# Adding the causal mask on VectorE inside the score pass instead of by a TensorE matmul

**Trace summary.** The page is one execution under the profiler, slowest core; times in us unless marked ns, Lnnn a source line. Parts: engine busy times, 40 slices in busy tenths (PEclk is TensorE's granted clock), DMA queues, the critical chain, the costliest instruction groups (busy, mean ns, idle before and its releaser), DMA issues.

```text
span 1635.0 us, 29307 instructions
## 1 busy us (share of the span) xinstructions
PE 1526.5 (93%) x9696; PEld 809.8 (50%) x9696; DVE 1049.0 (64%) x2107; ACT 701.0 (43%) x1434; POOL 277.3 (17%) x230
## 2 busy tenths in 40 slices
PE   6899999999999999997999999999999999988778
PEld 3444444444444444444555555555555555554434
DVE  6788663323333335657787787787778778887763
ACT  4445431211211222326566556565555656556300
POOL 1222200000000000012222222222222222321230
PEclk9999999999999999999999999999999999999879
DMA  6100010100100100000000000000000000000002
GB/s 221 39 20 0 20 39 20 38 19 19 38 19 19 35 16 17 16 17 17 17 3 15 16 16 16 16 16 0 16 16 16 16 16 16 1 17 1 7 27 77
DMA packets 11520, 39.81 MB, mean 24 GB/s; under 512 B 1616, under 2 KB 1616, under 8 KB 11472
## 3 DMA queue, kind: packets, MB, share of 16 engines
q1 hardware_dynamic: 11472, 39.17, 7.1%
HBM read 34.97 MB, written 4.19 MB: 24 GB/s over the span
## 4 chain that ended last, share of the span: by engine, by line
PE 42%; DVE 25%; issue 13%; ACT 9%; POOL 8%; DVEq 1%; DMA 0%; ACTq 0%; SPq 0%; POOLq 0%
PE bank L286 14%; PE bank L288 14%; PE bank L287 14%; POOL r_cos L1324 6%; DVE p_l L1094 4%; DVE bank L1079 4%; DVE r_sin L1070 3%; DVE r_sin L1069 3%; DVE r_cos L1068 3%; ACT p_h L764 3%; ACT p_e L755 2%; DVE x L951 2%; ACT pT L771 1%; DVE ao_l L1106 1%; POOL q_l L1327 1%
## 5 line engine op out<-in xcount | busy, mean ns | idle before, releaser
L286 PE MATMUL bank<-yT_h,w_h 128*128 (+1 forms) x1040 | 398.1, 383 | 14.4 <-DVE u L988 8.2
L287 PE MATMUL bank<-yT_l,w_h 128*128 (+1 forms) x1040 | 398.3, 383 | 0.0
L288 PE MATMUL bank<-yT_h,w_l 128*128 (+1 forms) x1040 | 398.3, 383 | 0.0
L1094 DVE SCALAR_TENSOR_TENSOR p_l<-p_e,sinv,p_h 128x512 f16<-128x512 f32 (+3 forms) x256 | 143.4, 619 | 88.8 <-ACT p_h L764 88.8
L1324 POOL TENSOR_TENSOR r_cos<-r_cos,r_sin 128x512 f32<-128x512 f32 x80 | 101.1, 1264 | 531.3 <-DVE r_sin L1070 531.3
L755 ACT ACTIVATE p_e<-bank,sneg 128x512 f32<-128x512 f32 (+3 forms) x256 | 132.0, 523 | 118.2 <-DVE bank L1079 118.2
L1038 DVE SCALAR_TENSOR_TENSOR gated<-bank,silu_g 128x512 f32<-128x512 f32 x64 | 44.2, 691 | 209.0 <-PE bank L288 208.6
L286 PEld LDWEIGHTS bank<-yT_h,w_h 128*128 (+1 forms) x1040 | 102.5, 99 | 135.2 <-issue 11.2
L722 ACT ACTIVATE silu_g<-bank 128x512 f32<-128x512 f32 x64 | 38.1, 595 | 295.3 <-PE bank L288 295.3
L288 PEld LDWEIGHTS bank<-yT_h,w_l 128*128 (+1 forms) x1040 | 102.6, 99 | 123.9 <-issue 4.2
L287 PEld LDWEIGHTS bank<-yT_l,w_h 128*128 (+1 forms) x1040 | 102.5, 99 | 112.1 <-issue 3.6
(11 more groups left out here) (130 smaller groups left out, 3006.1 us busy)
## 6 DMA issues: line engine op xcount, KB each, us to landing
stage<-w_in SPq DMA_DIRECT2D x21, 768.0 KB, 4.4
stage<-w_in SPq DMA_DIRECT2D x20, 640.0 KB, 3.9
out<-x SPq DMA_DIRECT2D x4, 1024.0 KB, 4.2
x<-x_in SPq DMA_DIRECT2D x3, 1024.0 KB, 9.4
x<-x_in SPq DMA_DIRECT2D x4, 256.0 KB, 3.6
rope_c<-rope_in SPq DMA_DIRECT2D x1, 256.0 KB, 9.8
rope_s<-rope_in SPq DMA_DIRECT2D x1, 256.0 KB, 9.5
stage<-w_in SPq DMA_DIRECT2D x1, 256.0 KB, 5.3
```

The lines of the kernel that those rows point to most:

```text
L286: nc.tensor.matmul(dst, ah, bh, start=first, stop=False)
L287: nc.tensor.matmul(dst, ah, bl, start=False, stop=False)
L288: return nc.tensor.matmul(dst, al, bh, start=False, stop=last)
L1094: nc.vector.scalar_tensor_tensor(out=p_l[:, s], in0=p_e[:, s], scalar=sinv[:, (h % 2) * NT + qb:(h % 2) * NT + qb + 1], in1=p_h[:, s], op0 ...
```

**Old kernel.**

| what | value |
|---|---|
| time, median of 3 runs | 1636.49 us (1636.06 to 1639.36) |
| profiled execution, span from first to last instruction | 1635.0 us |
| TensorE (PE) busy | 1526.5 us, 93% |
| VectorE (DVE) busy | 1049.0 us, 64% |
| ScalarE (ACT) busy | 701.0 us, 43% |
| GpSimd (POOL) busy | 277.3 us, 17% |
| attention, 731 to 1508 us: PE, DVE, ACT, POOL busy | 725.0, 616.2, 459.0, 192.7 us of 777 |
| mean granted TensorE clock | 0.981 of full speed |

**Computes.**

```python
scale = HEAD_DIM ** (-0.5)
scores = jnp.einsum('bqhd,bkhd->bhqk', xq, xk) * scale
causal_add = jnp.triu(jnp.full((S, S), MASK_NEG, dtype=jnp.float32), k=1)
scores = scores + causal_add[None, None]
probs = jax.nn.softmax(scores, axis=-1)
attn = jnp.einsum('bhqk,bkhd->bqhd', probs, xv).reshape(B, S, q_size)
return attn @ Wo
```

**Patch.** The fourth matmul of each score block goes, and the third of `mm3` closes the accumulation. The mask table in SBUF grows from 128 to 512 columns; its last 128 columns hold the triangle and the others zeros, so that its right-hand end fits each block. The VectorE instruction becomes a `tensor_tensor_reduce`: it adds the mask from SBUF to the scores in PSUM, scales by `-SCORE`, writes back, and reduces by minimum. The wait for each score tile is now made by `wait_alone`, which waits and then writes one column of a small scratch tile. That tile grows from 2 to 8 columns.

```diff
-        ones, pause = sb("ones", 1), sb("pause", 2)
+        ones, pause = sb("ones", 1), sb("pause", 8)
...
-        ident, causal = sb("ident", P, f16), sb("causal", P, bf16)
+        ident, causal = sb("ident", P, f16), sb("causal", L, bf16)
...
-                        mm3(bank[bk][:, at:at + n], q_h[:, qs], q_l[:, qs], k_h[:, 0:n], k_l[:, 0:n], True, False)
-
-                        i_ = nc.tensor.matmul(bank[bk][:, at + qb * P:at + n], ident[:, :], causal[:, :], start=False, stop=True)
+                        i_ = mm3(bank[bk][:, at:at + n], q_h[:, qs], q_l[:, qs], k_h[:, 0:n], k_l[:, 0:n], True, True)
                     i_.then_inc(s_ready, 1)
...
                 for i, (bk, parts) in enumerate(S_TILES):
-                    dve.wait_ge(s_ready, 3 * G + i + 1)
+                    wait_alone(s_ready, 3 * G + i + 1, 2 + 3 * (h % 2) + i)
                     for qb, at in parts:
                         s = bank[bk][:, at:at + (qb + 1) * P]
-                        nc.vector.tensor_scalar(s, s, -SCORE, None, ALU.mult, ALU.min, accum_out=sneg[:, o + qb:o + qb + 1]).then_inc(s_neg, 1)
+                        nc.vector.tensor_tensor_reduce(s, s, causal[:, L - (qb + 1) * P:L], -SCORE, 3.0e38, ALU.add, ALU.min,
+                                                       sneg[:, o + qb:o + qb + 1]).then_inc(s_neg, 1)
...
-    mask = np.triu(np.full((P, P), MASK_NEG, np.float32), 1).astype(ml_dtypes.bfloat16)
+    mask = np.triu(np.full((P, L), MASK_NEG, np.float32), 1 + L - P).astype(ml_dtypes.bfloat16)
```

**After the run.** About level: a run takes 0.17% more time than it did.

The change made the kernel a little slower: 1640.73 us against 1637.78 us, medians of 20 runs each. The ratio is 1.0017, 95% interval 1.0010 to 1.0024. Measured again on another occasion the ratio was 1.0013, interval 1.0004 to 1.0022. The 256 matmuls that went saved nothing.

A forecast was written before the change was run, and what follows sets the result against it. The prediction took TensorE as the busiest engine in attention, with no other far behind. From 1636.5 us it took off 10 for TensorE and added 5 for VectorE: 1631.5 us, range 1621 to 1648.

The forecast's parts named there:

- The step that failed: Attention, TensorE: mostly running without a gap, it gains 70% of the 14 us of removed mask matmuls, 10 us.
- The size of the work: Attention, TensorE: each removed mask matmul holds it 0.056 us, times 256, about 14 us.
- The cost of VectorE: Attention, VectorE: 11 us of memsets and up to 10 us from less overlap, about 5 us counted as lost.
- The equal durations that were expected: VectorE score pass, 512 columns: two-input instruction 682 ns against one-input 683 ns, so equal durations.
- The strongest way to the other side: VectorE score pass: successor starts 0.1 us later, 256 times, plus 11 less 14 us, about 1650 us; slower had chance 0.33.

**Why the prediction was wrong, and where it was right.**

The time lies inside the range that was given, but only because the range was wide: the forecast was faster by 5 us and the kernel became slower by about 3.

**The step that failed** took 70% of TensorE's 14 us as gained, 10 us, because TensorE "mostly runs without a gap" and is the busiest engine. The size of the work was right: the matmul held TensorE for 0.056 us, 0.9 us in each of the 16 units. But the gain on the path was zero. With the matmul alone left out and VectorE untouched, a unit of attention took 47.98 us, the same as before to a hundredth, and TensorE's gaps in it grew from 2.67 to 3.60 us. With two mask matmuls in place of one they shrank to 1.85 us and the unit grew by 0.08 us. The unit is set by a ring without TensorE: rotary products on VectorE, an add on GpSimd, rounding of the query and of the probabilities on ScalarE, the low half of the probabilities on VectorE, the next score pass. TensorE waits at a few places in a unit for what this ring delivers, and its 2.67 us of gaps are that waiting: work that is taken from it makes them longer. Its lead is not endless: with two mask matmuls a rotary product on VectorE had to wait for TensorE by 0.06 us, most of the 0.08. A share of busy time of 93% did not make it the limit. The Trainium skill (Perfetto Trace Analysis, Identifying the Most-Contended Engine) says that the busy share of TensorE's matmuls is not a good measure of how close a kernel is to its roofline, the most that the engine could do. What this trace shows is a neighbour of that: at 93%, TensorE was not even what set the pace, and 0.9 us of work in a unit could go or come for at most 0.08 us.

**The cost of VectorE was over-sized, on the right path.** The prediction put 11 us of memsets and up to 10 us of worse overlap in VectorE's order and counted 5 us of that as lost. With the new pass alone, the matmul kept, 15 units took 732.6 us against 731.4, so it costs about 1.2 us. The 59 ns of a memset do not add up on the ring: at the three passes of a unit that lie on it, the pass starts 0.61 us after the instruction before, where it was 0.60. At the other pass, behind a rotary product, it starts 0.82 us after it instead of 0.61, but there VectorE waits for GpSimd next, and that wait became shorter by 0.17 us. The equal durations that were expected nearly came about, 693 against 683 ns for 512 columns. That VectorE's added time does count was right. A product of 0.20 us ahead of each score pass lengthened the unit by 0.72 us and the kernel by about 13 us.

**The strongest way to the other side** had the right sign and the wrong size. It let the new instruction start its successor 0.1 us later, for 1650 us (its terms as written, 25.6 + 11 - 14, add up to 1659). The traces show 0.02 us for a whole pass on the ring.

**The main cause of the measured outcome:** the saved TensorE time became TensorE waiting, 1.0 us more in every unit of attention, so that no gain came. What is left in attention is a loss, VectorE's new pass on the ring, 0.07 us a unit. The 15 units between the first and the last record of one instruction went from 731.4 to 732.8 us, which is 1.3 us by the exact starts. This is the same in both profiles of the change (732.8 and 732.7 us) and both of the kernel before (731.4 twice).

**What stays open.** The medians differ by 2.2 to 3.0 us, the attention units by 1.3. The interval of the second comparison (1640.35 against 1638.12 us), 0.04 to 0.22%, holds 1.3 us; that of the first (1640.73 against 1637.78), 0.10 to 0.24% or 1.6 to 3.9 us, does not. With the matmul alone left out the kernel was 0.16% slower although its units took no longer. Part of such differences goes with the granted clock, of which each run has a mean: in that comparison 18 of 25 runs of the kernel before had 0.985 or more of full speed (median 1635.7 us, the other seven 1638.8), and only 6 of 30 runs of the three edited kernels (matmul away, new pass alone, two matmuls). Whether the edits lower the clock or chance did is not shown. The remainder lies outside these units, at the start or behind attention, where single executions differ by about as much. Two profiles of the unchanged program differ by 2.5 us before attention begins. From the last record of the instruction that marks the units to the end of the span they took 159.4 and 159.5 us, and both profiles of the change 157.7 us, less and not more. So these profiles do not show where the medians' remainder comes from. Of the 0.02 us that each pass on the ring lost, 0.008 us lie ahead of the pass, where its first memset stands, and 0.013 us between its first block and the second; no run has the pass without the memsets.

**What to carry to other kernels.**

Before counting work taken off an engine as gained, look at who releases the idle time of the other engines over one period of the loop. If they wait for each other in a ring and hardly ever for this engine, its gaps can take up all that is saved, however busy it looks. The same gaps take up added work only as far as its lead goes, here about 0.4 us at the tightest place that was seen. To test it, add or remove a little work on one engine and read the period between two records of the same instruction, which repeats to a hundredth of a microsecond where whole runs scatter by several microseconds.

**What the runs showed of the hardware.**

- A memset of one column on VectorE, recorded with 59 ns, came with a delay of 0.01 to 0.21 us, depending on its place (the pass behind it is a new instruction as well): behind a residual update the pass after it started 0.61 us from the update's start instead of 0.60, behind a rotary product on 64 partitions 0.82 us from the product's start instead of 0.61 (0.08 us of it came back in the step to the next block).
- The two-input pass with a reduction shows up as a custom instruction and takes nearly as long as the one-input one (693 and 683 ns for 512 columns, 327 ns both for 128).
- A 128x128 fp32 product of two SBUF operands on VectorE, running as GpSimd began its add, went with an add 0.11 us longer (1.38 against 1.27 us). The Trainium skill (SBUF — State Buffer, SBUF: two separate sides) tells of a port pair that VectorE with two SBUF inputs and GpSimd take in turn, the later one being blocked. The trace agrees that the two get in each other's way; it does not show a full block: the two records overlap by 0.24 us, and the add was longer by less than half of that.
- The same program began with TensorE's matmuls of 512 columns 0.22 us apart in one execution and 0.43 us apart, as at half the clock, in another (at 19 us), and the second was 2.5 us behind from 23 us until attention.
